# Starting the first attention unit after 12 instead of 22 steps' worth of row maxima

### Which function is being tuned?

```python
B, S, D = (2, 2048, 256); NUM_HEADS = 16; HIDDEN = 768      # hd = 16
def attention(x, W_exp, b_exp, W_comp, b_comp):
    q, k, v = split(einsum('bsd,de->bse', x, W_exp) + b_exp)   # to heads
    scores = einsum('bhqd,bhkd->bhqk', q, k) * rsqrt(hd)
    scores = where(causal, scores, -1e10)
    ctx = einsum('bhqk,bhkd->bhqd', softmax(scores), v)
    return einsum('bsd,de->bse', ctx, W_comp) + b_comp
def ffn(x, w_gate, w_up, w_down):                              # int32 weights / 127
    return (silu(x @ wg.T) * (x @ wu.T)) @ wd.T
x = x + attention(layernorm(x), ...)
x = x + ffn(layernorm(x), ...)
```

### Which lines change?

The prologue places the events of 12 steps instead of 22, which makes 45 events instead of 82. The other 37 are spread over the 40 steps of the first unit, which then places 50 steps' worth of maxima in its 40 steps, so that the lead is 22 again at its end. The turns of the weights begin after 14 events instead of 20 and are spread over the shorter prologue. The ring's bank follows from the running number of the event, and the wait for loaded q and k stands at the first scores event of a chunk. All later units have the events that they had.

```diff
-W_FIRST = 20
+W_FIRST = 14
+FIRST_LEAD = 12
@@ def ring_events(first, last):
+    if first:
+        return first_unit()[1]
...
-def first_events():
+def first_unit():
     maxima = maxima_events()
-    return [[[(0, e) for e in group] for group in maxima[a]]
-            + [[(0, ("max_rows", c))] for c in range(QC) if a == STEPS_BEFORE[c + 1] + 1] for a in range(LEAD)]
+    placed = []
+    for i in range(JU + LEAD):
+        u, a = divmod(i, JU)
+        placed += [(i + k / len(maxima[a]), [(u, e) for e in group]) for k, group in enumerate(maxima[a])]
+        for c in range(QC):
+            end = STEPS_BEFORE[c + 1] + 1
+            if i >= end and a == end % JU:
+                placed.append((i + 1 - 1 / P, [(u - end // JU, ("max_rows", c))]))
+    rate = (JU + LEAD - FIRST_LEAD) / JU
+    bounds = [0] + [FIRST_LEAD + rate * j for j in range(JU)] + [JU + LEAD]
+    before, *steps = [[group for at, group in placed if lo <= at < hi] for lo, hi in zip(bounds, bounds[1:])]
+    for c in range(1, QC):
+        steps[STEPS_BEFORE[c] + 2].append([(0, ("ctx_rows", c - 1))])
+    return before, steps
@@ TensorE
+                if kind == "scores" and (u, c) not in begun:
+                    begun.add((u, c))
+                    pe.wait_ge(ops[b].loaded[c], loads_of(u, b, QK_LOADS))
...
+            for k, (unit, event) in enumerate(prologue):
+                fill(unit, event, k)
+                while q < 6 * W_BANKS and k + 1 >= W_FIRST + (before_steps - W_FIRST) * q // (6 * W_BANKS):
+                    turn_weights(q)
+                    q += 1
```

More of the change, by code:

```diff
@@ L376, in ring_events @@
                 now.append([(u - end // JU, ("max_rows", c))])
-            if i == start and not (first and c == 0):
+            if i == start:
                 now.append([(0 if c else -1, ("ctx_rows", (c - 1) % QC))])
@@ L434, in attend @@
         pv_done, out_copied, inv_done = sem("pv_done"), sem("out_copied"), sem("inv_done")
-        prologue = first_events()
-        before_steps = len(in_order(prologue))
+        prologue = [e for group in first_unit()[0] for e in group]
+        before_steps = len(prologue)
+        first_len = len(in_order(ring_events(True, False)))
         step_len = len(in_order(ring_events(False, False)))
         last_events = len(in_order(ring_events(False, True)))
-        assert step_len % RING == 0 and len(in_order(ring_events(True, False))) == step_len - 1
         NDIAG = CT * PAIRS
@@ L449, in ring_start @@
         def ring_start(s):
[L451 to L457, removed]
+            return before_steps + (first_len + (s - 1) * step_len if s else 0)
         def in_step(unit, event, s, first=False, last=False):
@@ L509, in _ @@
             store_rest(sp)
-            for k, (unit, event) in enumerate(in_order(prologue)):
+            for k, (unit, event) in enumerate(prologue):
                 if event[0] == "max_rows":
@@ L602, in _, with take @@
         def _(dve):
-            def take(u, event, k, start):
+            def take(u, event, start):
                 kind, c = event[0], event[1]
-                bank = ring[k % RING]
+                bank = ring[start % RING]
                 masked = kind == "scores" and event[4] == c
@@ L615, in take @@
                         if masked:
-                            read = dve.tensor_tensor_reduce(unread[:, k % RING, here], bank[:, here], consts.mask[:, CH - n:CH],
+                            read = dve.tensor_tensor_reduce(unread[:, start % RING, here], bank[:, here], consts.mask[:, CH - n:CH],
                                                             1.0, NEG, ALU.add, ALU.max, to)
@@ L645, in take @@
                                       inv_sum[:, c % 2, :, None].to_broadcast([P, CT * UH, HD]), ALU.mult).then_inc(ring_free, 1)
-            for k, (unit, event) in enumerate(in_order(prologue)):
-                take(unit, event, k, k)
+            for k, (unit, event) in enumerate(prologue):
+                take(unit, event, k)
             def step(i, b, first, last):
@@ L652, in step @@
                 for k, (unit, event) in enumerate(in_order(ring_events(first, last))):
-                    take(s + unit, event, slot_base(first) + k, ring_start(s) + k)
+                    take(s + unit, event, ring_start(s) + k)
             all_steps(dve, step)
-            take(2 * UG - 1, ("ctx_rows", QC - 1), slot_base(False) + last_events, ring_start(2 * UG - 1) + last_events)
+            take(2 * UG - 1, ("ctx_rows", QC - 1), ring_start(2 * UG - 1) + last_events)
         @block.tensor
@@ L660, in _, with fill @@
             pe.sem_inc(pv_done, PC)
-            def fill(u, b, event, k, start):
-                kind, c = event[0], event[1]
-                bank = ring[k % RING]
+            begun = set()
+            def fill(u, event, start):
+                kind, c, b = event[0], event[1], u % B
+                bank = ring[start % RING]
+                if kind == "scores" and (u, c) not in begun:
+                    begun.add((u, c))
+                    pe.wait_ge(ops[b].loaded[c], loads_of(u, b, QK_LOADS))
                 if start >= RING:
@@ L732, in turn_weights @@
                 mm.then_inc(w_turned, 1)
[L734 to L744, removed]
+            q = 0
+            for k, (unit, event) in enumerate(prologue):
+                fill(unit, event, k)
+                while q < 6 * W_BANKS and k + 1 >= W_FIRST + (before_steps - W_FIRST) * q // (6 * W_BANKS):
+                    turn_weights(q)
+                    q += 1
             pe.wait_ge(w_kept, 6 * W_BANKS)
@@ L754, in fills @@
                     for unit, event in events:
-                        fill(s + unit, b ^ (unit == 1), event, slot_base(first) + k, ring_start(s) + k)
+                        fill(s + unit, event, ring_start(s) + k)
                         k += 1
                 for j, ((c, jj), now) in enumerate(zip(ORDER, ring_events(first, last))):
[L759 to L763, removed]
                     if jj == 0:
@@ L778, in _ @@
                 weigh(2 * UG - 1, 1, *ORDER[a - LAG])
-            fill(2 * UG - 1, 1, ("ctx_rows", QC - 1), slot_base(False) + last_events, ring_start(2 * UG - 1) + last_events)
+            fill(2 * UG - 1, ("ctx_rows", QC - 1), ring_start(2 * UG - 1) + last_events)
 class Constants:
```

### Where does the old version spend its time?

How to read it: one execution, slowest core, us unless ns; L and a number is a source line. 1 busy time by engine, 2 the same in 40 slices (tenths; PEclk the granted TensorE clock), 3 DMA queues, 4 the chain that set the end, 5 groups by cost and what they waited for, 6 DMA issues and landing times. The chain is left out here.

```text
span 1241.3 us, 19635 instructions
## 1 busy us (share of the span) xinstructions
PE 1174.3 (95%) x7272; PEld 666.2 (54%) x7272; DVE 953.7 (77%) x2402; ACT 683.1 (55%) x877; POOL 171.9 (14%) x321
## 2 busy tenths in 40 slices
PE   6999999999999999999999999999998599999998
PEld 5884544444434444444444444444432388888887
DVE  6877779986898989999989998999970355555553
ACT  4333346754675766676777677667678222222222
POOL 2102311021111102112111110210210311111100
PEclk9995569975997999999999999999999799999999
DMA  6997032022104202400510510330001111111101
GB/s 199 311 305 224 2 64 56 16 50 49 36 6 80 55 7 35 98 7 7 103 31 2 99 36 6 72 62 6 10 6 35 56 35 51 52 52 51 52 18 34
DMA packets 135775, 76.78 MB, mean 62 GB/s; under 512 B 91136, under 2 KB 114688, under 8 KB 135680
## 3 DMA queue, kind: packets, MB, share of 16 engines
q1 hardware_dynamic: 135680, 75.53, 24.3%
HBM read 45.62 MB, written 29.36 MB: 60 GB/s over the span
## 5 line engine op out<-in xcount | busy, mean ns | idle before, releaser
L591 ACT ACTIVATE probs<-score_ps 128x1024 f32<-128x1024 f32 (+3 forms) x640 | 537.4, 894 | 266.5 <-PE score_ps L691 262.5
L619 DVE TENSOR_REDUCE part_max<-ring 128x1 f32<-128x512 f32 x768 | 485.6, 683 | 54.1 <-PE ring L673 51.0
L673 PE MATMUL ring<-qk_sb 48*128 48x512 f32 (+3 forms) x1280 | 438.1, 467 | 22.7 <-DVE part_max L619 7.2
L673 PEld LDWEIGHTS ring<-qk_sb 48*128 48x128 f32 x1280 | 212.4, 200 | 339.9 <-DVE part_max L619 206.7
L711 PE MATMUL out_ps<-probs,v_sb 128*32 128x512 f32 (+3 forms) x2560 | 318.0, 571 | 0.0
L691 PE MATMUL score_ps<-qk_sb 50*128 50x512 f32 (+3 forms) x1280 | 260.1, 406 | 3.6 <-ACT probs L591 3.1
L616 DVE CUSTOM_DVE_ANT_0 unread<-ring,mask 128x384 bf16<-128x384 f32 (+3 forms) x512 | 225.9, 486 | 33.3 <-PE ring L673 32.7
L550 POOL TENSOR_SCALAR_AFFINE_SELECT probs<-probs 128x256 f32<-128x256 f32 x256 | 102.8, 408 | 720.5 <-ACT probs L591 717.9
L691 PEld LDWEIGHTS score_ps<-qk_sb 50*128 50x128 f32 x1280 | 148.0, 197 | 50.8 <-ACT probs L591 41.5
L931 ACT ACTIVATE silu<-g_ps 128x512 f32<-128x512 f32 x48 | 28.6, 595 | 123.1 <-PE u_ps L1066 123.1
L711 PEld LDWEIGHTS out_ps<-probs,v_sb 128*32 128x32 f32 x2560 | 51.6, 110 | 78.8 <-issue 68.5
(11 more groups left out here) (99 smaller groups left out, 1175.5 us busy)
## 6 DMA issues: line engine op xcount, KB each, us to landing
qk_sb<-qk_scratch SPq DMA_DIRECT2D x384, 64.0 KB, 2.4
qk_scratch<-qk_sb SPq DMA_DIRECT2D x32, 512.0 KB, 5.1
xt<-in_L_attn_x SPq DMA_DIRECT2D x8, 512.0 KB, 4.9
v_scratch<-v_sb SPq DMA_DIRECT2D x8, 512.0 KB, 5.4
v_sb<-v_scratch SPq DMA_DIRECT2D x32, 128.0 KB, 3.1
ctx_scratch<-ctx_out SPq DMA_DIRECT2D x32, 128.0 KB, 2.0
ctx_now<-ctx_scratch SPq DMA_DIRECT2D x8, 512.0 KB, 4.0
xr<-in_L_attn_x SPq DMA_DIRECT2D x8, 512.0 KB, 5.0
```

Of the source, the lines that this page charges most:

```text
L591: act.activation(probs[:, n % PRING, :, lo:CH], score_ps[pair][:, :, lo:CH], ACT.Exp, scale=SCALE).then_inc(probs_done, 1)
L619: read = dve.tensor_reduce(to, bank[:, here], AX.X, ALU.max)
L673: mm = pe.matmul(bank[:, e * n:(e + 1) * n], ops[b].q(h, ROWS, slice(q_at, q_at + P)), ops[b].k(h, ROWS, slice(x * CH, x * CH + n)), start ...
```

### How fast was the old version?

| | |
|---|---|
| median of 3 runs | 1244.78 us (1243.29 to 1245.72) |
| the profiled execution | 1242.98 us, span 1241.3 us |
| TensorE (PE) busy | 1174.3 us, 95% of the span |
| VectorE (DVE) busy | 953.7 us, 77% |
| ScalarE (ACT) busy | 683.1 us, 55% |
| mean granted TensorE clock | 0.929 of full speed |

### Faster or slower?

Run time went up by 2.2%.

| | before | after |
|---|---|---|
| median | 1244.03 us (4 runs, 1229.62 to 1245.72) | 1269.11 us (4 runs, 1261.24 to 1271.53) |
| the profiled execution, span | 1241.3 us | 1269.8 us |
| mean granted TensorE clock | 0.929 | 0.912 |
| first exponential of the first unit starts | 151.1 us | 135.6 us |
| store of that unit's chunk 0, 1, 2, 3 context starts | 174.6, 195.7, 224.6, 265.0 us | 163.4, 198.5, 244.7, 293.1 us |

The change made the kernel slower: the ratio after to before is 1.0217, 95% interval 1.0129 to 1.0305, about 27 us. Runs more than 1.5% above the fastest of their kernel are left out of the ratios but not out of the medians, and three of the five executions traced in the experiments (late maxima alone, lead grown by step 22, maxima one step earlier) are such runs.

A forecast was written before the change was run, and what follows sets the result against it. TensorE was taken to bound the prologue at half clock, TensorE and VectorE both nearly full later in the first unit. Prologue and unit nearly cancel (+1); with 4 us waits and 1 to 2 us clock, about +6: 1251 us, range 1240 to 1263.

The forecast's parts named there:

- Slower: Whole kernel: the time goes up, to 1251 us; chances 0.60 for slower, 0.17 for the same, 0.23 for faster.
- The prologue's gain: Prologue: 37 fewer ring events save 15.6 us, handover waits cost about 4, so the first unit starts some 12 us earlier.
- VectorE's extra work in the first unit: First unit: the moved events, mostly 0.68 us reductions, give VectorE about 23 us more work.
- The unit's growth: First unit: 10 of VectorE's 14.7 idle us are filled, so it grows by 13 us and cancels the prologue's saving (+1).
- The term for the half clock: TensorE's gaps may lengthen a stretch at the half clock, 1 to 2 us on average.
- The late maxima: First unit, steps 12 and 24: late max_rows of chunks 2 and 3 hold TensorE and the ring, 4 us in all.
- The other side: First unit: moved events fill both engines' gaps at full clock, growth 8 against 15 saved, about 1238 us; faster had chance 0.23.

### Why the prediction had the direction right and the size too small

The kernel took 1269.11 us; 1251 us was forecast, with a range up to 1263. Slower was the likeliest outcome named, but by the medians the loss was 25 us and not 6. Step by step:

- **The prologue's gain.** Some 12 us were expected from 37 fewer events, less a wait at the weights' handovers. The first exponential of the first unit moved from 151.1 to 135.6 us, 15.5 us, with 5.2 us of waits for ScalarE's rounding in the prologue, where 4 were put. This step was about right, 3.5 us too small.
- **VectorE's extra work in the first unit.** 23 us were expected, and its busy time there grew from 99.64 to 123.07 us, 23.4. Right.
- **The unit's growth, the step that failed.** It was argued that 10 of VectorE's 14.7 idle us would be filled, so that the unit grows by 13 us. It grew by 43.6 us, from 113.9 to 157.5, and VectorE's idle time rose from 14.3 to 34.4 us. The term for the half clock, put at 1 to 2 us without a row behind it, is what was mis-sized: length times (1 - granted clock) over the unit went from 14.8 to 42.5 us, 27.7 us more. The remaining 15.9 us of growth took back the prologue's 15.5.
- **The late maxima.** In the changed kernel the maxima of a chunk are turned only just ahead of the step that needs them. Waits at two steps were expected, 4 us in all; they were 2.3 and 4.2 us, so the mechanism was there and the size a little low. With the late maxima alone in the old schedule the ratio of times was 1.0045 (0.9988 to 1.0102). With them put one step earlier in the changed kernel, which cut the wait from 6.5 to 1.3 us, the kernel was still slower than before, 1.0152 (1.0050 to 1.0253). So by whole runs they are the smaller cause. Single traces divide it less clearly: the first unit ended 15.3 us late with the late maxima alone, 17.3 with the moved events alone and 28.1 with the change, and the first of the change's two falls of the clock began 1.1 us into the wait of 2.3.
- **The other side.** The rival of 1238 us had the moved events fill gaps in both engines at the full clock. Before the change TensorE was busy 84.02 of 86.60 us in the unit's full-clock part, and with the extra events its idle time over the unit grew, from 2.8 to 14.6 us.

**The main cause** is the 37 events placed in a unit that had little room for them on either engine, and most of the loss is time at the half clock of TensorE. With more ring events to a step, TensorE waits more for VectorE's reductions to free a bank: in the unit these waits grew from 1.3 to 5.4 us, in pieces of 0.5 us at most. Its busy share at the full clock drops; in these traces the clock then goes to the half, where two of the ring's matmuls take 1.04 us instead of 0.51, and TensorE becomes the limit. The clearest trace is that of a kernel with a first lead of 17 steps, which moves half as many events and has no wait for maxima: TensorE was busy 18.32 of 20.00 us and VectorE 17.95, then 11 us passed at a clock of 0.53, in which TensorE was busy 10.58 us and VectorE only 6.33. In the changed kernel the unit's mean clock was 0.73 where it had been 0.87. A kernel with all 37 events moved, but its lead grown back by step 22 so that no maxima came late, had 0.75 and ended the unit 17 us late. It held a clock of 1.00 over the 52 us behind step 22, where the rate of events was the old one again. Besides the change itself, four kernels with moved events had ratios of 1.012 to 1.016, two of them with intervals that reach just under 1; of the kernel with the lead of 17, all four runs together give 1.011.

The Trainium skill, "TensorE: Matmul & The Clock Gate", section "A second HAM failure mode: psum-queue depth-cycling", describes a kernel that cycles through PSUM banks, so that TensorE idles briefly between groups of matmuls often enough for its clock to go back and forth between the two levels. The trace with a lead of 17 agrees, with TensorE 92% busy ahead of the fall, no wait of a matmul above 0.4 us there, and two falls of some 10 us and one of 3 in the unit.

What stays open is what sets off a fall. A share of 92% does not by itself: in the changed kernel the clock held at 1.00 for the unit's last 45.40 us with TensorE busy 42.11. In three kernels with the same moved events the clock fell at the same step, the last of chunk 2, with TensorE busy 10.3 to 10.6 of 11.8 us, whether VectorE was busy 11.1 or, relieved by narrower reductions, 9.1. That speaks for the order of the ring's events more than for VectorE's total load, but no run changed that order alone. It also stays open how the loss divides: with VectorE relieved of 21 us the unit ended 23 us earlier, but the clock's first rise, 60 us earlier, accounts for that, and this rise is not settled by the schedule either, as two kernels with the same first ten steps saw it at 175 and at 208 us. So the parts of the loss, read from one trace each, are rough; the ratios carry what is sure.

### What carries over to other kernels?

Moving work from a stage where one engine waits into a stage where two engines were nearly full saved nothing here: read the idle time of both in the stage that receives it, and ask whose idle time the new work will lengthen. On TensorE the price of the gaps was not the gaps: its idle time in the unit grew by 11.8 us, and length times (1 - granted clock), summed over the unit, by 27.7. Compare that sum in both traces before the single waits are counted. And when a lead is shortened, look up for every result that goes through a DMA which step needs it; one step of distance took the wait here from 6.5 to 1.3 us.

### What did the runs show of the hardware that was not expected?

- The granted clock fell to the half while TensorE was busy about nine tenths of the time (18.32 of 20.00 us, 18.91 of 20.90 us), with no matmul waiting longer than 0.5 us ahead of the fall. Elsewhere it held at 1.00 with a like share (42.11 of 45.40 us). Once down, it stayed so with TensorE busy nearly all the time: 38.19 of 40.00 us with the lead grown by step 22, and 71.94 of 74.30 us in the changed kernel with earlier maxima, the line below.

```profile
134.20:208.50 74.30, 71.94 (x295) 30.95 (x293) 53.34 (x127) 30.64 (x38) 6.41 (x16) 0.50 0.26 54
```

- Later units, with the same instructions in all kernels, fell to the half at places that differ from trace to trace (before at 263 us, after at 589 us, with late maxima alone at 775 us), each for about 47 us. In four of the seven traces what followed was alike too: some 68 us at the full clock, then 17 at the half. That goes with the wide spread of the runs of the kernel before, 1226 to 1246 us for most of them.
